# A graph network on one core: 98 edge tiles in place of 100, and inverse deviations as exp(-0.5 ln) in the third layer

**Profiler page.** How to read it: one execution, slowest core, us unless ns; L and a number is a source line. 1 busy time by engine, 2 the same in 40 slices (tenths; PEclk the granted TensorE clock), 3 DMA queues, 4 the chain that set the end, 5 groups by cost and what they waited for, 6 DMA issues and landing times. The chain is left out here.

```text
span 2447.9 us, 51153 instructions
## 1 busy us (share of the span) xinstructions
PE 2072.3 (85%) x12429; PEld 1603.0 (65%) x12429; DVE 1931.7 (79%) x6246; ACT 1535.6 (63%) x4995; POOL 1480.0 (60%) x1755
## 2 busy tenths in 40 slices
PE   4999889888867749997777997566769999899995
PEld 3887777777655539996665996456646666555553
DVE  4655999999779977885775776588768888698885
ACT  2777666666668867775665886477734444355553
POOL 2776888888644445554785773222246556478886
PEclk9999999999989979998998998899879999899998
DMA  6676667666544445655785554344343333212221
GB/s 128 233 233 214 226 226 231 225 230 225 195 146 151 144 139 159 191 176 158 240 250 162 182 194 138 117 137 149 121 127 83 87 89 88 70 50 67 64 66 37
DMA packets 291546, 376.19 MB, mean 154 GB/s; under 512 B 59002, under 2 KB 142896, under 8 KB 291258
## 3 DMA queue, kind: packets, MB, share of 16 engines
q1 hardware_dynamic: 253128, 321.34, 41.0%
q0 software_dynamic: 25600, 51.09, 7.7%
q10 hardware_dynamic: 12530, 0.50, 0.4%
HBM read 167.38 MB, written 206.80 MB: 153 GB/s over the span
## 5 line engine op out<-in xcount | busy, mean ns | idle before, releaser
L1985 DVE SCALAR_TENSOR_TENSOR phase_added<-phase_p_w,relation,phase_added 128x128 f32<-128x128 f32 x1200 | 344.8, 343 | 11.2 <-PE phase_p_w L1899 8.5
L1899 PE MATMUL phase_p_w<-w_rel,phase_rowsT 128*128 128x512 f32 (+1 forms) x600 | 260.5, 527 | 0.4 <-ACT phase_rowsT L1951 0.4
L315 PE MATMUL phase_p_h<-W2c,phase_g 128*128 128x128 f32 x1568 | 206.2, 287 | 58.7 <-ACT phase_g L268 44.6
L473 POOL TENSOR_TENSOR phase_o<-phase_y,phase_r 128x512 f32<-128x512 f32 x98 | 106.7, 1089 | 244.0 <-DVE phase_r L279 243.1
L315 PEld LDWEIGHTS phase_p_h<-W2c,phase_g 128*128 128x128 f32 x1568 | 195.9, 201 | 85.8 <-issue 83.4
L1899 PE MATMUL phase_p_w<-w_rel2c,phase_rowsT 128*128 128x512 f32 (+1 forms) x600 | 245.2, 527 | 0.4 <-ACT phase_rowsT L1951 0.4
L803 POOL DMA_INDIRECT phase_rows<-H,src_row x200 | 195.6, 978 | 57.7 <-issue 40.2
L803 POOL DMA_INDIRECT phase_rows<-X,src_row x200 | 191.7, 959 | 63.7 <-PE phase_p_T L1584 39.6
L253 ACT ACTIVATE phase_sq<-phase_y 128x512 f32<-128x512 f32 x294 | 181.6, 632 | 48.2 <-DVE phase_y L382 44.5
L322 PE MATMUL phase_p_g<-phase_x1T,W 128*128 128x512 f32 x392 | 204.6, 604 | 2.2 <-PEq L694 1.3
L274 DVE TENSOR_REDUCE phase_ss<-phase_sq 128x4 f32<-128x512 f32 x294 | 198.5, 675 | 3.1 <-ACT phase_sq L253 2.0
(11 more groups left out here) (268 smaller groups left out, 6651.8 us busy)
## 6 DMA issues: line engine op xcount, KB each, us to landing
H<-phase_h SPq DMA_DIRECT2D x196, 256.0 KB, 3.1
X<-phase_x SPq DMA_DIRECT2D x196, 256.0 KB, 3.2
phase_same<-same_keys SPq DMA_DIRECT2D x175, 256.0 KB
phase_xT<-in_x_columns SPq DMA_DIRECT2D x98, 256.0 KB, 3.7
Z<-phase_x SPq DMA_DIRECT2D x98, 256.0 KB
phase_x<-X SPq DMA_DIRECT2D x98, 256.0 KB, 3.6
out<-phase_o SPq DMA_DIRECT2D x98, 256.0 KB
H<-R SPq DMA_DIRECT2D x50, 256.0 KB, 2.5
```

What stands on the lines that cost most here:

```text
L315: last = self.nc.tensor.matmul(self.P["p_h2"][:, t, :], self.buf(f"g{k}", g)[:, t, :], self.W["W2c"][:, k, :], start=(k == 0), stop=(k == 1))
L1899: nc.tensor.matmul(p_w[(PARTS * (t % UNROLL) + n) % BANKS][:, 0:b - a, :], rowsT[v][:, :], w[:, a:b, :], start=True, stop=True).then_inc(s ...
L1985: nc.vector.scalar_tensor_tensor(out=added[v][r % 2][:, :], in0=p_w[(PARTS * (t % UNROLL) + n) % BANKS][:, r % RG, :], scalar=plane(D["rel ...
```

**Old kernel.**

| what | value |
|---|---|
| median of 3 runs | 2446.22 us (2440.66 to 2448.28) |
| the profiled execution | 2449.7 us, span 2447.9 us |
| TensorE busy | 2072.3 us, 85% |
| VectorE busy | 1931.7 us, 79% |
| ScalarE busy | 1535.6 us, 63% |
| GpSimd busy | 1480.0 us, 60% |
| mean granted clock of TensorE | 0.947 |

**Reference program.**

```python
edge_index = jnp.stack([src, dst])
x = _layernorm(x + _L0_gnn_ref(x, src, dst, ...), axis=-1)      # attention, 8 heads, + x @ Ws + bs
x = _layernorm(x + _L1_gnn_ref(x, edge_index, W1, b1, W2, b2), axis=-1)   # GCN twice, relu between, self loops
x = _layernorm(x + _L2_gnn_ref(x, edge_index, W, a_src, a_dst), axis=-1)  # GAT, 4 heads
x = _layernorm(x + _L3_gnn_ref(x, node_vec, edge_weight, edge_attr_42, ...), axis=-1)  # relational GCN twice, 10 relations
...
def _layernorm(x, axis=-1, eps=1e-05):
    m = jnp.mean(x, axis=axis, keepdims=True)
    v = jnp.var(x, axis=axis, keepdims=True)
    return (x - m) / jnp.sqrt(v + eps)
...
def _gat_head(x, src, dst, Wh, asrc, adst):
    h = x @ Wh
    e = jax.nn.leaky_relu((h @ asrc)[src] + (h @ adst)[dst], negative_slope=ALPHA)
    m = jax.ops.segment_max(e, dst, num_segments=N)
    ex = jnp.exp(e - m[dst])
    denom = jax.ops.segment_sum(ex, dst, num_segments=N)
    out = jax.ops.segment_sum((ex / denom[dst])[:, None] * h[src], dst, num_segments=N)
    return jax.nn.elu(out)
```

**Change tried.** The slots are 98 tiles of 128 (12544), in 7 blocks of 14 where there were 10 of 10; 25 passes remain, the last of two tiles, and each operation on a pass is cut to the tiles in it (`tiles_in`, `ends_pass`). In the third layer's rows, and in the dense groups whose norm lies beside them, the inverse deviation is made on ScalarE as exp(-0.5 ln(v + eps)), a logarithm in one step and an exponential in the next, in place of a square root on ScalarE and a reciprocal on VectorE. All of ScalarE's table loads are written by hand: one at the start, one or two in each softmax-weight stage, one at the start of the last stage. The hunks left out cut slices of a pass to its tiles in the same manner.

```diff
-BLOCKS, BLOCK = 10, 10
+BLOCKS, BLOCK = 7, 14
 T = BLOCKS * BLOCK
 SLOTS = T * F
 UNROLL = 4
 GATHERS = 5
-PASSES = T // UNROLL
...
+def tiles_in(j):
+
+    return min(UNROLL, T - UNROLL * j)
+
+
+def ends_pass(t):
+    return t % UNROLL == UNROLL - 1 or t == T - 1
+
...
-        eng.wait_ge(self.sem(t), 16 * (self.stages * (T // GATHERS) + t // GATHERS + 1))
+        eng.wait_ge(self.sem(t), 16 * (self.stages * len(range(t % GATHERS, T, GATHERS)) + t // GATHERS + 1))
...
+        self.logs_from = self.SLOTS
+
+    def by_logarithm(self, g):
+
+        return 4 * g + 20 >= self.logs_from
...
+        if (g := self.group(s, 21)) is not None and self.by_logarithm(g):
+            self.made(act, "sd4", g)
+            self.made(act, "r4", g, 1)
+            self.left(act, "r4", "o", g)
+            act.activation(self.buf("r4", g)[:, :], self.buf("sd4", g)[:, :], ACT.Exp, scale=-0.5).then_inc(self.S["r4"], 1)
         if (g := self.group(s, 20)) is not None:
-            self.root(act, "sd4", "ss4", "r4", g, "eps", 1.0 / F)
+            if self.by_logarithm(g):
+                self.made(act, "ss4", g)
+                self.left(act, "sd4", "r4", g)
+                act.activation(self.buf("sd4", g)[:, :], self.buf("ss4", g)[:, :], ACT.Ln, bias=self.W["eps"][:, :], scale=1.0 / F).then_inc(self.S["sd4"], 1)
+            else:
+                self.root(act, "sd4", "ss4", "r4", g, "eps", 1.0 / F)
         if (g := self.group(s, 18)) is not None:
...
-        if (g := self.group(s, 21)) is not None:
+        if (g := self.group(s, 21)) is not None and not self.by_logarithm(g):
             self.inverse(dve, "r4", "sd4", "o", g)
...
+                act.preload_act_table_set("sqrt_and_others")
...
-def weights_of_edges(nc, io, W, D, beside, count, scale):
+def weights_of_edges(nc, io, W, D, beside, count, scale, logs_after=False):
...
+    EXPONENTIAL = 23
     places = beside.take(STEPS, count)
+    if logs_after:
+        beside.dense.logs_from = places[EXPONENTIAL].start
...
-        half = BLOCKS // 2
+        half = (BLOCKS + 1) // 2
...
-                    part = D["scores"][:, n * T // 2:(n + 1) * T // 2, :].rearrange("p t h -> p (t h)")
-                    nc.vector.tensor_tensor(part, part, p_back[n][:, 0:half * P], ALU.subtract).then_inc(s["shifted"], 1)
+                    blocks = range(n * half, min(BLOCKS, (n + 1) * half))
+                    part = D["scores"][:, blocks[0] * BLOCK:(blocks[-1] + 1) * BLOCK, :].rearrange("p t h -> p (t h)")
+                    nc.vector.tensor_tensor(part, part, p_back[n][:, 0:len(blocks) * P], ALU.subtract).then_inc(s["shifted"], 1)
...
-                until(23)
+                until(EXPONENTIAL)
+                act.preload_act_table_set("natural_log_exp_and_others")
                 act.wait_ge(s["shifted"], 2)
                 act.activation(D["scores"][:, :, :], D["scores"][:, :, :], ACT.Exp, scale=scale).then_inc(s["weights_ready"], 1)
+                if not logs_after:
+                    act.preload_act_table_set("sqrt_and_others")
                 until(STEPS)
...
+    def logarithm(self, act, t):
+        s = self.s
+        if ends_pass(t):
+            j = t // UNROLL
+            act.wait_ge(s["moments_kept"], j + 1)
+            wait(act, s["inverse_dev_full"], j)
+            self.nc.scalar.activation(self.dev[:, :], self.kept[j % 2][:, :, 1:2].rearrange("p t a -> p (t a)"), ACT.Ln,
+                                      bias=self.W["eps"][:, :]).then_inc(s["dev_full"], 1)
+
+    def exponential(self, act, t):
+        s = self.s
+        if ends_pass(t):
+            j = t // UNROLL
+            act.wait_ge(s["dev_full"], j + 1)
+            wait(act, s["normal_full"], UNROLL * j)
+            self.nc.scalar.activation(self.inverse[:, :], self.dev[:, :], ACT.Exp, scale=-0.5).then_inc(s["inverse_dev_full"], 1)
...
-                        norm.deviation(act, t)
+                        norm.logarithm(act, t)
+                    if (t := at(k, 14)) is not None:
+                        norm.exponential(act, t)
...
                     if (t := at(k, 17)) is not None:
                         y = plane(D["Y"], t, 0, F)
...
+                if not hidden:
+                    act.preload_act_table_set("sqrt_and_others")
...
-            weights_of_edges(nc, io, W, D, beside, 24, 1.0)
+            weights_of_edges(nc, io, W, D, beside, 24, 1.0, logs_after=True)
...
```

More of the change, by code:

```diff
@@ L29 @@
 GATHERS = 5
-PASSES = T // UNROLL
+PASSES = (T + UNROLL - 1) // UNROLL
 PAD_KEY = 1 << 16
@@ L732, in step @@
                         pool.wait_ge(s[f"sources_loaded{k % SOURCES}"], 16 * (k // SOURCES + 1))
-                        part = sources[k % SOURCES][0:T, :, :]
+                        part = sources[k % SOURCES][0:T, 0:tiles_in(k), :]
                         pool.tensor_scalar(part, part, starts[:, 0:1], None, ALU.is_ge).then_inc(s["steps_full"], 1)
@@ L745, in step @@
                         wait(pe, s["hits_full"], j - 1)
-                        for u in range(UNROLL):
+                        for u in range(tiles_in(j)):
                             slots = sources[j % SOURCES][:, u, :]
@@ L773, in step @@
                         wait(dve, s["found_full"], j - 1)
-                        nc.vector.scalar_tensor_tensor(out=hits[j % 2][:, :, :], in0=p_apart[j % 2][:, :, :], scalar=0.0,
-                                                       in1=ordinal[:, :].unsqueeze(1).to_broadcast([F, UNROLL, F]),
+                        n = tiles_in(j)
+                        nc.vector.scalar_tensor_tensor(out=hits[j % 2][:, 0:n, :], in0=p_apart[j % 2][:, 0:n, :], scalar=0.0,
+                                                       in1=ordinal[:, :].unsqueeze(1).to_broadcast([F, n, F]),
                                                        op0=ALU.is_equal, op1=ALU.mult).then_inc(s["hits_full"], 1)
@@ L898, in step @@
                         wait(dve, s[f"same_stored{j % 2}"], 16 * (j // 2))
-                        nc.vector.tensor_tensor(same[j % 2][:, :, :], keys[j % 2][:, :, :],
-                                                D["dst_col"][:, t:t + UNROLL].unsqueeze(2).to_broadcast([F, UNROLL, F]), ALU.is_equal).then_inc(s["same_full"], 1)
+                        n = tiles_in(j)
+                        nc.vector.tensor_tensor(same[j % 2][:, 0:n, :], keys[j % 2][:, 0:n, :],
+                                                D["dst_col"][:, t:t + n].unsqueeze(2).to_broadcast([F, n, F]), ALU.is_equal).then_inc(s["same_full"], 1)
                 over_all_tiles(step, places, lambda i: beside.dense.dve(dve, i))
@@ L1065, in clear, with first @@
             pool.memset(m[:, :, :], 0.0).then_inc(self.s["link_cleared"], 1)
+    def first(self, j):
+        return T - UNROLL * j - tiles_in(j) if self.backwards else UNROLL * j
     def load(self, sp, j):
-        n, tiles = j % LOADS, (PASSES - 1 - j if self.backwards else j) * UNROLL
+        n, tiles, count = j % LOADS, self.first(j), tiles_in(j)
         if j < LOADS:
@@ L1071, in load @@
         wait(sp, self.s[self.used], UNROLL * (j - LOADS + 1))
-        sp.dma_start(self.same_[n][:, :, :], self.io["same"][:, tiles:tiles + UNROLL, :]).then_inc(self.s[f"tables_loaded{n}"], 16)
-        sp.dma_start(self.link_[n][self.slot:self.slot + 1, :, :].rearrange("p t e -> p (t e)"),
-                     self.marks[tiles:tiles + UNROLL, :].rearrange("(a t) e -> a (t e)", a=1)).then_inc(self.s[f"tables_loaded{n}"], 16)
+        sp.dma_start(self.same_[n][:, 0:count, :], self.io["same"][:, tiles:tiles + count, :]).then_inc(self.s[f"tables_loaded{n}"], 16)
+        sp.dma_start(self.link_[n][self.slot:self.slot + 1, 0:count, :].rearrange("p t e -> p (t e)"),
+                     self.marks[tiles:tiles + count, :].rearrange("(a t) e -> a (t e)", a=1)).then_inc(self.s[f"tables_loaded{n}"], 16)
     def step(self, sp, k):
@@ L1083, in place @@
     def place(self, t):
-        u = t % UNROLL
-        return (t // UNROLL) % LOADS, UNROLL - 1 - u if self.backwards else u
+        j = t // UNROLL
+        return j % LOADS, (mirrored(t) if self.backwards else t) - self.first(j)
     def ready(self, pe, t):
@@ L1100, in edge_rows @@
 def edge_rows(table, j):
-    return table[N + UNROLL * j * F:N + UNROLL * (j + 1) * F, :].rearrange("(t p) f -> p t f", p=F)
+    return table[N + UNROLL * j * F:N + (UNROLL * j + tiles_in(j)) * F, :].rearrange("(t p) f -> p t f", p=F)
 def store_pass(sp, table, src, ready, stored, t):
-    if t % UNROLL == UNROLL - 1:
+    if ends_pass(t):
         sp.wait_ge(ready, t + 1)
-        sp.dma_start(edge_rows(table, t // UNROLL), src[:, t + 1 - UNROLL:t + 1, :]).then_inc(stored, 16)
+        sp.dma_start(edge_rows(table, t // UNROLL), src[:, t // UNROLL * UNROLL:t + 1, :]).then_inc(stored, 16)
 def sum_to_here(pe, nc, p_sum, loads, values, whole, width, s, t):
@@ L1193, in square @@
     def square(self, act, Y, j):
-        act.wait_ge(self.s["y_full"], UNROLL * (j + 1))
+        n = tiles_in(j)
```

(52 more changed lines are left out.)

17 lines of the change are left out of this document (8 added, 9 removed).

**After the run.** Change in run time: -3.2%.

The changed kernel took 2365.97 us, median of 4 runs (2363.85 to 2367.89), beside 2445.59 us before (2440.66 to 2448.28, 4 runs). The ratio is 0.9676, 95% interval 0.9658 to 0.9695: 79.6 us less. The two profiled spans differ by 82.7 us (2447.9 and 2365.2 us).

What follows compares the result with a forecast made beforehand. The VectorE-ScalarE loop was taken to bound the third layer's rows, TensorE the last two stages. Gains of 30, 12, 4, 12 and 8 us sum to 66, less 5 held back: 61 us less, 2385 us, range 2363 to 2408.

Steps and rivals of the forecast that it cites:

- a loop in the third layer's rows: Third layer's rows: VectorE makes `low`, ScalarE answers with exponential and root, VectorE waits; this sets the pass, about 9 us.
- The rival: Third layer's rows, from the experiments: ScalarE's total time, holding up copies TensorE's sums wait for, is the cost; no chance given.
- The gain of 1.2 us a pass: Third layer's rows: net gain per pass from the changed inverse and loads, times 25, 30 us less.
- the loads' whole 2.56 us: Third layer's rows: both table loads of a pass, 1.28 us each, leave the loop of VectorE and ScalarE.
- the later exponential: Third layer's rows: inverse ready only after the next step's copies and a small ScalarE operation, giving back about 1.3 us.
- this floor: Third layer's rows: VectorE's own 81 per cent busy time allows no pass below about 7.4 us.
- Two tiles less in the third layer's rows, 4 us: Third layer's rows: two tiles fewer to compute, 4 us less.
- The last two stages, the relation rows, 12 us: Last two stages, limited by TensorE: two tiles fewer in each, at 2.9 and about 3.0 us a tile, 12 us.
- The two softmax-weight stages, 8 us together: Softmax-weight stages: 896 columns instead of 1280 cut long VectorE operations by 30 per cent, 8 us after hiding behind transfers.
- Two tiles less in the other tile stages: Other tile stages, sharing time with dense work that does not shrink: estimated 12 us less over all of them.
- The 5 us held back for partial passes and new waits: Whole kernel: 5 us taken off the 66 us sum for partial passes and waits that reappear.
- The stated way to a slower kernel: Exponential, one step later, holds VectorE 4 us longer per pass than the loads: 100 us more, about 2510 us; slower, chance 0.02.

**Why the prediction was right in its time, and where its terms were off.**

The forecast was 61 us less, 2385 us with a range of 2363 to 2408 us; measured was 2366 us, 79.6 us less, near the lower end of the range. The main cause of the outcome is double. Two tiles fewer took 2.2 per cent: alone, with the square root and the automatic loads kept, the kernel ran at 0.9781 of the time before, about 54 us less. Taking ScalarE's table loads out of the loop with VectorE took 1.3 per cent: alone, with 100 tiles, it ran at 0.9869, about 32 us less. A pass below is four tiles, and its length is a mean over 20 of the 25 passes of the third layer's rows.

**That VectorE and ScalarE form a loop in the third layer's rows, in which each waits for the other, and the two table loads lie in it: right, though the first load lay in it only in part.** The rival was that ScalarE's total time counts. Two loads of 1.28 us a pass put back inside the loop raised the ratio from 0.9676 to 0.9864 (46 us); the same two, one step after the inverse was made, raised it to 0.9713 (9 us). VectorE's wait for the inverse over the stage was 56.7 us with the first and 16.4 us with the second. It had been 32.1 us before and is 6.1 us now. The first load of a pass ran ahead of the exponential's wait for VectorE's `low`; in 14 of 24 passes before, `low` was finished only after that load had begun, so a part of the load ran while ScalarE would have waited in any case.

**The gain of 1.2 us a pass: right as a sum (8.50 us with 98 tiles and the root, 7.26 us now, 1.24 us), from two terms that were both too large; that their errors cancelled is luck.** The forecast took off the loads' whole 2.56 us and gave 1.3 us back for the later exponential. With the new inverse and a load at each of its old places, one ahead of the elu exponential and one ahead of the logarithm, a pass was 8.80 us. So the loads were worth 8.80 - 7.26 = 1.54 us, and the later exponential gives back 8.80 - 8.50 = 0.30 us, a difference that is not clear of the noise in the whole time. The loads were worth less than their length for two reasons. A part of the first one was hidden, as said: with both loads behind the elu exponential a pass was 0.51 us longer than with one ahead of it. And VectorE became the limit: 8.80 less 2.56 us would be 6.24 us, and VectorE alone has 6.95 us of work in a pass, in the middle of the stage 96 per cent of the time. That this floor lay near 7.4 us, as forecast, was too high: the pass before was 8.67 us and not 9, and 81 per cent of it is 7.0. In the pass that was looked at, the two copies between the logarithm and the exponential found their inputs ready, which would make the later exponential cheap.

The Trainium skill, "ScalarE: Activation LUTs", section "What ACT_TABLE_LOAD costs", gives about 1283 ns for a load and about 1380 ns more for a drain at every switch to another set. The load agrees, 1283 ns in every row here. The drain is not in these traces, and here the measurement decides: a load that began at 1650.64 us for 1.28 us was followed by the square root at 1651.93 us, and ScalarE's idle time ahead of the loads was 0.4 us over 24 of them. The same page, section "Table sets: the hidden batching unit", says that one set, `natural_log_exp_and_others`, holds exponential and logarithm, so that going from one to the other needs no second load. The trace agrees: 49 loads in this stage before, none now, with all loads placed by hand.

**Two tiles less in the third layer's rows, 4 us: right.** With the tiles alone changed the stage was 5.2 us shorter.

**The last two stages, the relation rows, 12 us for two tiles less in both together: right.** Measured 6.5 and 6.8 us.

**The two softmax-weight stages, 8 us together: right.** Measured 4.7 and 3.7 us. In the first of them a scan over 112 x 896 took 2.0 us with 98 tiles, where one over 80 x 1280 took 2.8 us.

**Two tiles less in the other tile stages, estimated at 12 us: too small, the term that missed by most, 8 us.** With 98 tiles and the root, against 100 tiles and the logarithm, whose code for these stages is the same but for the tiles and the loads, source rows and attention messages were 7.5 us shorter, the attention rows 0.5, the second layer's two stages 4.6 and 4.4, and the third layer's messages 2.4: 19 us. Between the traces of before and after they differ by 20 us. The attention rows alone give next to nothing. This stage takes the dense slots that are left over, and the stage ahead of it now takes four fewer: TensorE has 720 matmuls there where it had 696. That they are 2.1 us longer than in the trace before is not the tiles' doing, as with 100 tiles and the logarithm they took 188.3 us with the same 696 matmuls.

**The 5 us held back for partial passes and new waits: nothing of it shows.** The two traces differ by 82.7 us, and no stage but the attention rows is longer. The stated way to a slower kernel, VectorE held 4 us longer in each pass, is refuted by the 6.1 us that it now waits in all 25.

Two things remain. The opening was 3.6 us shorter after, and neither half of the change explains it: it was 33 us in the profiles with either half alone too. The one trace of the kernel before may be the odd one: there VectorE waited for the edge attributes until 21.4 us, in the traces of the two halves until 18.4 and 19.0 us. And a pass was 7.26 us with 98 tiles and 7.51 us with 100. VectorE's own work was the same, 6.95 and 6.92 us a pass, so the difference is waiting; no run tells why.

**What to carry to other kernels.**

Look for the engine that stands idle while a table load runs. Removing the loads is worth what that engine can still use before its own work becomes the limit, here 1.54 of 2.56 us a pass. Where a stage must switch, a load placed behind the result that others wait for costs far less (9 us in all for two loads in each of 25 passes) than one ahead of it (46 us); where a root and an exponential alternate, exp(-0.5 ln) keeps one set. Cutting padding, 100 tiles to 98, paid 3.3 us a tile in each of the last two stages, and 0.3 us a tile in the attention rows, which fill up with other work.

**What the runs showed of the hardware.**

- A load of a set that is already active costs as much as a switch. The kernel with `natural_log_exp_and_others` loaded twice in each pass, and no other set between, has 1283 ns for each of these loads:

```profile
L1794 ACT ACT_TABLE_LOAD x25 | 32.1, 1283 | 0.5
L1805 ACT ACT_TABLE_LOAD x25 | 32.1, 1283 | 0.5
```

- A load starts at once behind the operation ahead of it, and two follow each other without a gap, as ScalarE's order of time in the kernel with both loads outside the loop shows:

```profile
1614.89 0.27 ACT L1801 COPY phase_x3T<-phase_p_T 128x128 f32<-128x128 f32 x1
1615.17 1.28 ACT L1807 ACT_TABLE_LOAD   x1
1616.46 1.28 ACT L1808 ACT_TABLE_LOAD   x1
1617.76 0.30 ACT L464 ACTIVATE phase_sd<-phase_ss,eps 128x4 f32<-128x4 f32 x1
```

- An automatic load did not wait for the input of the operation that it serves. Over the third layer's rows of the kernel before, ScalarE stood idle 0.4 us ahead of the loads of the elu exponential, and 4.9 us between such a load and its exponential:

```profile
L1738 ACT ACT_TABLE_LOAD x24 | 30.8, 1283 | 0.4
...
L1738 ACT ACTIVATE phase_grown<-phase_low 128x512 f32<-128x512 f32 x25 | 15.8, 630 | 4.9 <-DVE phase_low L1768 4.7
```

- TensorE's granted clock in the third layer's rows, a mean between its two levels of 1.2 and 2.4 GHz, was higher where the passes were shorter: 0.86 of full speed with both loads in the loop, 0.88 before, 0.92 with the loads outside, 0.95 after. Its matmuls took 161.6 us before and 149.4 us after, 14 fewer of 982 among them; since TensorE is 75 per cent busy there after, and VectorE 96 in the middle of the stage, I read this as a consequence and no separate gain. That is not shown; no run holds the clock fixed.
